# The first recurrence's cell state in a PSUM bank, updated in place

### What does this kernel compute?

```python
def ffn(x):                     # T = 8 steps, 512 rows, 128 features
    c = broadcast(in_c, (512, 128))
    for t in range(8):
        f = sigmoid(x[t] @ wf.T + c @ uf.T + bf)
        i = sigmoid(x[t] @ wi.T + c @ ui.T + bi)
        g = tanh(x[t] @ wc.T + c @ uc.T + bc)
        c = f * c + i * g
    return tanh(x @ wo.T + c @ uo.T + bo)      # for all t, with the final c

x = x + 0.5 * ffn(layernorm(x))
x = x + attn(layernorm(x))      # its own layernorm, three mixed products, a decayed scan, one product
x = x + 0.5 * ffn(layernorm(x))
```

### What was edited?

The first FFN's c is no longer an SBUF tile. It lives in bank 1: `fc` is written there, `ig` is added to it in place, and `c_hi` and `c_lo` are made from it. The second FFN keeps its SBUF tiles `fc` and `c`. Bank 1 was the second bank of the row transposes, so all transposes of whole slices now go to bank 0 and each waits for the `x_lo` of the slice before, where it waited for the one two before. The banks of `ps_h` are ordered anew, so that bank 1 is written by the output product of slice 3. In the first slot, GpSimd computes the scalars of slice 2 after the first `ig` and those of slice 3 after the second, where both stood between the two. The two warm-up matmuls at the end of the first slot write bank 2 and wait for the first gate to have been read.

```diff
-        ps_h = bank[1:8] + bank[5:6]
+        ps_h = bank[2:5] + bank[1:2] + bank[5:8] + bank[5:6]
+        ps_c = bank[1]
...
-                sc_e.activation(x_hi[:, t], ps_t0[par][:], ACT.Copy).then_inc(s("x0_hi"), 1)
+                sc_e.activation(x_hi[:, t], ps_t[:], ACT.Copy).then_inc(s("x0_hi"), 1)
...
-                    if hf == 0:
-                        if t == 0:
-                            sc0(2, 0)
+                    if t == 0:
+                        sc0(2 + hf, hf)
+                    elif hf == 0:
                         sc0(t + 3, 1 - t % 2)
...
-                v_e.tensor_tensor(x_lo[:, t], ps_t0[par][:], x_hi[:, t].bitcast(F32),
+                v_e.tensor_tensor(x_lo[:, t], ps_t[:], x_hi[:, t].bitcast(F32),
                                   ALU.subtract).then_inc(s("x0_lo"), 1)
...
-            def forget(t, cols):
+            def forget(t, cols, dst, old):
 
                 if t == 0:
-                    return v_e.tensor_scalar(fc[:, cols], gate[:, 2, cols], V["in_c"], 0.0, ALU.mult, ALU.add)
-                return v_e.tensor_tensor(fc[:, cols], gate[:, 2, cols], c[:, cols], ALU.mult)
+                    return v_e.tensor_scalar(dst[:, cols], gate[:, 2, cols], V["in_c"], 0.0, ALU.mult, ALU.add)
+                return v_e.tensor_tensor(dst[:, cols], gate[:, 2, cols], old[:, cols], ALU.mult)
...
-                    forget(t, cols).then_inc(s(f"fc1_{hf}"), 1)
+                    forget(t, cols, ps_c, ps_c).then_inc(s(f"fc1_{hf}"), 1)
...
-                    v_e.tensor_tensor(c[:, cols], fc[:, cols], ig[:, cols], ALU.add).then_inc(s(f"c1_{hf}"), 1)
+                    v_e.tensor_tensor(ps_c[:, cols], ps_c[:, cols], ig[:, cols], ALU.add).then_inc(s(f"c1_{hf}"), 1)
...
-                    v_e.tensor_copy(c_hi[:, cols], c[:, cols]).then_inc(s(f"c1_hi{hf}"), 1)
+                    v_e.tensor_copy(c_hi[:, cols], ps_c[:, cols]).then_inc(s(f"c1_hi{hf}"), 1)
...
-                    v_e.tensor_tensor(c_lo[:, cols], c[:, cols], c_hi[:, cols].bitcast(F32),
+                    v_e.tensor_tensor(c_lo[:, cols], ps_c[:, cols], c_hi[:, cols].bitcast(F32),
                                       ALU.subtract).then_inc(s(f"c1_lo{hf}"), 1)
...
-                    forget(tp, slice(0, N)).then_inc(s("fc2"), 1)
+                    forget(tp, slice(0, N), fc, c).then_inc(s("fc2"), 1)
...
-                wait(pe, "x0_lo", t - 1 if t > 1 else 1)
-                transpose4(ps_t0[par], y_rows[:, par]).then_inc(s("t0"), 1)
+                if t == 1:
+                    wait(pe, half_name("x0_lo", 0), 1)
+                else:
+                    wait(pe, "x0_lo", t)
+                transpose4(ps_t, y_rows[:, par]).then_inc(s("t0"), 1)
...
                 if first:
-                    warm_up(ps_t0[0], 2)
+                    wait(pe, "gate1_0", 1)
+                    warm_up(ps_half[0][0], 2)
```

### What does the profiler show before the change?

How to read it: one execution, slowest core, us unless ns; L and a number is a source line. 1 busy time by engine, 2 the same in 40 slices (tenths; PEclk the granted TensorE clock), 3 DMA queues, 4 the chain that set the end, 5 groups by cost and what they waited for, 6 DMA issues and landing times.

```text
span 178.7 us, 2916 instructions
## 1 busy us (share of the span) xinstructions
PE 163.4 (91%) x869; PEld 129.2 (72%) x869; DVE 135.6 (76%) x381; ACT 112.0 (63%) x229; POOL 111.1 (62%) x203
## 2 busy tenths in 40 slices
PE   6599999999968989989999999999999998879992
PEld 3297998899865758666878778688686875567781
DVE  2986899979984937667996979969797696825354
ACT  3568898886543456677769668586694834614550
POOL 1757699964540498898978979789798170620000
PEclk9958999999999999999999999999999999999999
DMA  5930000000000000000000000000000000000066
GB/s 183 338 126 2 4 2 2 0 4 0 0 0 2 0 4 0 0 0 0 2 4 0 0 2 2 4 0 0 0 0 0 4 2 0 2 0 0 4 235 235
DMA packets 2896, 5.18 MB, mean 29 GB/s; under 512 B 448, under 2 KB 448, under 8 KB 2880
## 3 DMA queue, kind: packets, MB, share of 16 engines
q1 hardware_dynamic: 2592, 4.72, 7.3%
q10 hardware_dynamic: 288, 0.27, 0.4%
HBM read 2.89 MB, written 2.10 MB: 28 GB/s over the span
## 4 chain that ended last, share of the span: by engine, by line
PE 50%; DVE 21%; POOL 12%; issue 8%; ACT 4%; DMA 2%; DVEq 0%; POOLq 0%; ACTq 0%
PE bank L692 12%; PE bank L694 11%; PE bank L693 11%; PE bank L698 9%; PE bank L866 5%; POOL sc L319 5%; DVE fc L525 3%; POOL ig L371 3%; DVE c L551 2%; DVE c_lo L559 2%; DVE s_sb L640 2%; DVE bn L444 2%; DMA X<-x 2%; POOL sc L317 1%; DVE c_hi L556 1%
## 5 line engine op out<-in xcount | busy, mean ns | idle before, releaser
L692 PE MATMUL bank<-x_hi,wx_hi 128*128 128x256 f32 (+1 forms) x88 | 32.6, 370 | 1.0 <-DVE x_lo L653 0.7
L164 ACT ACTIVATE y_rows<-X,sc 128x128 f32<-128x128 f32 x56 | 23.6, 486 | 14.7 <-POOL sc L321 14.7
L693 PE MATMUL bank<-x_hi,wx_lo 128*128 128x256 f32 (+1 forms) x88 | 30.0, 340 | 0.0
L694 PE MATMUL bank<-x_lo,wx_hi 128*128 128x256 f32 (+1 forms) x88 | 29.9, 340 | 0.0
L319 POOL TENSOR_TENSOR sc<-sc,minus_half 128x4 f32<-128x4 f32 (+1 forms) x25 | 27.2, 1089 | 2.1
L692 PE MATMUL bank<-c_hi,wc_hi 128*128 128x256 f32 (+1 forms) x71 | 25.1, 353 | 3.0 <-DVE c_lo L559 3.0
L694 PE MATMUL bank<-c_lo,wc_hi 128*128 128x256 f32 (+1 forms) x71 | 23.1, 326 | 0.0
L693 PE MATMUL bank<-c_hi,wc_lo 128*128 128x256 f32 (+1 forms) x71 | 23.1, 325 | 0.0
L207 ACT ACTIVATE gate<-bank,v_cols 128x256 f32<-128x256 f32 x42 | 16.9, 474 | 7.4 <-PE bank L694 7.3
L387 POOL TENSOR_SCALAR res<-x,sc 128x128 f32<-128x128 f32 x32 | 20.9, 666 | 0.4 <-POOL sc L328 0.4
L692 PEld LDWEIGHTS bank<-x_hi,wx_hi 128*128 128x128 f32 x88 | 17.4, 198 | 4.5 <-DVE x_lo L653 1.7
(11 more groups left out here) (97 smaller groups left out, 367.1 us busy)
## 6 DMA issues: line engine op xcount, KB each, us to landing
X<-x SPq DMA_DIRECT2D x8, 256.0 KB, 5.5
out<-X SPq DMA_DIRECT2D x8, 256.0 KB, 2.0
w_t<-weights SPq DMA_DIRECT2D x2, 256.0 KB, 4.9
w_t<-weights ACTq DMA_DIRECT2D x1, 256.0 KB, 3.8
v_cols<-vectors ACTq DMA_DIRECT2D x1, 5.5 KB, 3.2
```

What stands on the lines that cost most here:

```text
L164: i = sc_e.activation(dst[:, n], src[:, n], ACT.Identity, scale=sc[:, ln, par, scale_at, n:n + 1], bias=sc[:, ln, par, bias_at, n:n + 1])
L692: t_e.matmul(dst, w_hi, r_hi, start=start, stop=False)
L693: t_e.matmul(dst, w_lo, r_hi, start=False, stop=False)
L694: return t_e.matmul(dst, w_hi, r_lo, start=False, stop=stop)
```

### How long did it take before?

| | us | share of the span |
|---|---|---|
| time of the kernel, median of 3 | 179.0 | |
| time of the profiled execution | 180.51 | |
| its span | 178.7 | |
| PE busy | 163.4 | 91% |
| DVE busy | 135.6 | 76% |
| ACT busy | 112.0 | 63% |
| POOL busy | 111.1 | 62% |

### What was predicted before the run?

In the first FFN VectorE and TensorE were both taken as nearly full. Gains of 0.5 to 1 us in slots 1 to 5 and 1.5 to 2 in 6 and 7, less at most 0.3, gave 2.4 us: 176.6 us, 174.4 to 178.8.

### Faster or slower?

The edit saved 1.3% of the run time.

The changed kernel takes 176.78 us (median of 4 runs, 176.54 to 177.41), the kernel before, with one more run, 179.25 us (178.68 to 180.72): a ratio of 0.9866, 95% interval 0.9828 to 0.9904. It is 1.3% faster, 2.4 to 2.5 us.

A forecast was written before the change was run, and what follows sets the result against it.

The forecast's parts named there:

- fc, c and c_lo come down to about 430 ns: First FFN, VectorE: from 678, 518 and 536 ns to about 430 ns, removing 6.7 us of VectorE time.
- The row that it was drawn from: Kernel before: x_lo reading a PSUM bank never stretches, 679 to 692 ns in eight runs.
- The cast loses an estimated 0.1 us each: First FFN, VectorE: c_hi loses by reading PSUM, 0.1 us x 16 = 1.6 us.
- One bank makes the transposes wait for x_lo: TensorE, slots 1 to 5: transposes wait for the end of x_lo, 0.5 to 0.7 us in each slot.
- A slot can't be shorter than about 5.0 us: Slots 1 to 5, mean 5.2 us: most of the gain is eaten, 0.5 to 1 us stays.
- Slots 6 and 7 bring another 1.5 to 2 us: End of first FFN: no transposes follow and c no longer lasts 1.95 us, gaining 1.5 to 2 us.
- The later scalars of slice 3 cost at most 0.3 us: First FFN: computing the scalars of slice 3 later costs at most 0.3 us.
- The route by which the time might have ended on the other side: x_lo later, five slots lengthened by 0.7 us each, slower casts add 1 us: 181 us; slower by over 1% 0.06.

### Why was the prediction right?

The prediction was 176.6 us, 174.4 to 178.8; the changed kernel takes 176.78 us.

The main cause. The change makes the kernel 2.5 us faster (179.25 to 176.78 us) because c in a PSUM bank frees VectorE from being held up by GpSimd. With c back in SBUF and all the rest of the change kept, the kernel took 181.35 us, ratio to before 1.0119 (1.0058 to 1.0181), slower than before. That GpSimd's work beside it is the cause of the longest instruction is shown by a pair of runs: with one GpSimd instruction of about 2 us (mix_lo) left out, the kernel before gained 1.6 us (ratio 0.9911) and its c beside it went from 1.95 to 0.42 us, while the changed kernel without it took 176.80 us and gained nothing that can be measured. This hold-up alone is worth 1.5 of the 1.7 us that the change gains in slots 6 and 7. For the 1.0 us that it gains in slots 1 to 5 the evidence is the run with c back in SBUF, where these slots took 26.33 us instead of 25.09.

The Trainium skill's "GPSIMD Engine Reference", section "Key points", says that GpSimd shares its SBUF interfaces with VectorE and that contention arises with VectorE instructions that have two SBUF inputs or run in a 2-port mode; the traces agree for GpSimd's wide instructions, with fc, c or c_lo of up to 1.95 us with two SBUF inputs and at most 433 ns for all three with one in PSUM, but not for GpSimd's instructions on 128x4 elements: in the second FFN a c_lo of 128x512 with two SBUF inputs that began inside one took its usual 0.69 us.

The terms of the sum, one by one:

- fc, c and c_lo come down to about 430 ns, 6.7 us of VectorE time: right. They measured 428, 424 and 421 ns, from 678, 518 and 536: 14 x 0.250 + 16 x 0.094 + 16 x 0.115 = 6.8 us. The row that it was drawn from was weaker evidence than it was taken for: the x_lo with its PSUM operand took 679 to 692 ns in the kernel before, but in that trace not one x_lo ran beside a wide GpSimd instruction, only beside GpSimd's instructions on 128x4 elements or beside nothing. What settles it is the changed kernel, where c took 0.43 us beside mix_lo.
- The cast loses an estimated 0.1 us each, 1.6 us: right, 316 to 414 ns, 1.6 us. The first slot's two fc, which multiply a gate by the initial c, lost as much each (335 to 455 ns); the sum had no term for them. The Trainium skill's "VectorE: DVE Perf Modes", section "Why PSUM operands drop a tier", says that a PSUM operand limits an fp32 instruction to its plain rate; the medians of the cast, 294 ns from SBUF and 416 from PSUM, agree.
- One bank makes the transposes wait for x_lo, 0.5 to 0.7 us in each of slots 1 to 5: the wait is there in all five slots, but its size was too large. It measured 0.53, 0.31, 0.32, 0.25 and 0.19 us, 1.6 us together. The forecast read 0.53 us off slot 5 of the kernel before, where the transposes began that long before x_lo ended. There x_lo stood behind a stretched fc (0.76 us); in the changed kernel fc takes 0.43 us and x_lo comes sooner.
- A slot can't be shorter than about 5.0 us, so that 0.5 to 1 us of the gain stays in slots 1 to 5: right in number, in part by luck. The five slots took 25.09 us, 5.02 each, against 26.12 before, 1.0 us less. VectorE's busy time in them fell by 3.2 us, so most of what it gained was indeed eaten. But the 5.0 us was not worked out, and it does not fit the forecast waits: with the 23.50 us that TensorE was busy there, waits of 0.5 to 0.7 us a slot would have given 26.0 to 27.0 us, next to no gain or a loss. The kernel with c back in SBUF bears this out: its transposes waited 2.9 us, and with 23.46 us of TensorE's busy time its five slots took 26.33 us. The forecast gain came only because the waits were 1.6 us together. That this floor is the order on TensorE, with the transposes between x_lo and the next x products, and not VectorE's or ScalarE's work, was shown by moving the transposes behind the first half's products: the five slots then took 22.90 us, and the kernel 174.61 us, 2.2 us less, while VectorE and ScalarE did the same work.
- Slots 6 and 7 bring another 1.5 to 2 us: right, 10.10 to 8.43 us, 1.7 us, and for the reason given, since leaving out mix_lo alone brought 1.5 us there.
- The later scalars of slice 3 cost at most 0.3 us: a little too low. With the two sets of scalars together again the second slot began 0.4 us earlier (17.86 instead of 18.25 us); on the whole kernel that run gave 176.59 us, which the runs can't tell from 176.78.

The sum of terms, 1.0 + 1.7 - 0.4 = 2.3 us, is near the 2.5 us between the medians and the 2.1 us between spans at a full clock (177.0 and 174.9). The route by which the time might have ended on the other side (x_lo late, five slots lengthened by 0.7 us) did not occur, for the reason given: shorter fc and c pull x_lo forward. With c in SBUF it was closer: the transposes waited 2.9 us in the five slots, these took 26.33 us (26.12 before), and the kernel was slower than before.

### What carries over to other kernels?

Where VectorE and GpSimd run side by side, look at the spread of one VectorE instruction: minimum 412 and maximum 1052 ns for the same shape is a sign of contention, and the neighbour of the long ones on GpSimd's timeline names the cause. Before an instruction with a PSUM operand is taken as the measure of what would be gained, look whether it ever ran beside the same neighbour. A bank taken from a double buffer can cost another engine a wait; put that wait behind one that the engine has to make anyway. Here the transposes needed only another place in TensorE's order, and about twice the gain was there: a ratio to before of 0.9725 instead of 0.9866, 174.61 instead of 176.78 us.

### What did the runs show of the hardware?

The hold-up has a clear shape in the traces: a VectorE instruction with two SBUF inputs that is held up beside a wide GpSimd tensor instruction (128x256 elements or more) ends 0.27 to 0.29 us after that one ends, however long it still had. In slots 1 to 7 of the kernel before, 14 instructions of fc, c and c_lo are longer than 0.45 us, and all 14 end so. Two pairs:

```profile
42.55 1.02 POOL L356 TENSOR_SCALAR mix_hi<-mix 128x768 fp32r<-128x768 f32 x1
42.79 1.05 DVE L525 TENSOR_TENSOR fc<-gate,c 128x256 f32<-128x256 f32 x1
```

```profile
29.13 0.75 POOL L371 TENSOR_TENSOR ig<-gate 128x256 f32<-128x256 f32 x1
29.32 0.84 DVE L559 TENSOR_TENSOR c_lo<-c,c_hi 128x256 fp32r<-128x256 f32 x1
```

mix_hi ends at 43.57 and fc at 43.84; ig ends at 29.88 and c_lo at 30.16; with mix_lo it is 50.16 and 50.44 us. The cast c_hi, with one SBUF input, is held up too: beside an ig it took 0.70 us instead of 0.29.

```profile
50.12 0.90 POOL L371 TENSOR_TENSOR ig<-gate 128x256 f32<-128x256 f32 x1
50.48 0.70 DVE L556 CAST c_hi<-c 128x256 fp32r<-128x256 f32 x1
```

It also goes the other way: four of GpSimd's ig, which began within a few hundredths of a microsecond of such a VectorE instruction or during it, took 0.90 to 1.03 us, where the others took 0.73 to 0.76 (one of these began in the last 0.12 us of a c_lo). In slots 1 to 5 GpSimd's busy time fell from 20.7 to 16.5 us with c in PSUM, and VectorE's from 24.8 to 21.5:

```profile
19.33:45.45 26.12, 24.98 (x208) 23.82 (x206) 24.75 (x70) 21.78 (x54) 20.71 (x34) 1.00 0.01 2
```

Which engine is held when both begin together is not clear from the traces: a c_lo that began at 47.16 us, 0.01 us after ig, took 0.43 us and ig 1.03, while a c_lo at 41.87 us, 0.03 us after ig, took 0.99 us and ig 0.74. GpSimd's power of 128x4 elements, 1.01 us long, did not hold the cast c_hi up, which took 0.27 us in the middle of one (26.55 us, the power ran from 25.97 to 26.98). Nor did it hold an instruction with two SBUF inputs that began inside it, the c_lo of the second FFN, which took its usual 0.69 us; the power took 1.19 us there.

```profile
99.67 1.19 POOL L319 TENSOR_TENSOR sc<-sc,minus_half 128x4 f32<-128x4 f32 x1
100.03 0.69 DVE L613 TENSOR_TENSOR c_lo<-c,c_hi 128x512 fp32r<-128x512 f32 x1
```

The runs show this shape but not how the two engines take turns.
